# Cross-attention value products transposed, two heads in two column halves, and one batch's key sums parked in DRAM

## The chip, the cores and the metric

The kernel runs on one core of a Trainium2 chip. Five engines work side by side, each through its own list of instructions in order, and wait for one another through semaphores: TensorE (PE; its weight loads are listed apart as PEld), VectorE (DVE), ScalarE (ACT), GpSimd (POOL) and SyncE (SP), which here only starts transfers. The metric is device time in microseconds; lower is better.

## The reference, cut to what matters

One decoder layer with three parts, each added to the residual stream. x has 2 batches of 512 rows of width 256; the context has 2 batches of 1024 rows.

```
x = x + attn(layernorm(x))             # linear attention with kernel features, then an ELU feed-forward
x = x + xattn(layernorm(x), ctx)       # 16 query heads, one shared key head and value head of width 64
x = x + experts(layernorm(x))          # 8 heads choose 10 of 4096 experts each by product keys

# xattn, after both inputs are normed
sim  = einsum('bhid,bjd->bhij', q, k)  # k: one head for all 16 query heads, 1024 keys
attn = softmax(sim)
out  = einsum('bhij,bjd->bhid', attn, v)         # the value products
out  = out.reshape(b, n, 1024) @ Wo + (silu(gate) * h) @ Wff2
```

In attn each query feature is divided by its product with the sum of all key features of its batch: den = sum over m of qf[m] * (sum over n of kf[n, m]). That sum over n is the "key sums" of the change.

## The kernel before, in words

The 1024 rows of x are 8 tiles of 128 rows, tiles 0 to 3 of the first batch and 4 to 7 of the second. First come the loads and, for all tiles, keys and values of both attentions and the key sums (`ksum`, L96, one copy per batch, the same in all 128 partitions, written at L515). Then each engine has a loop over tiles, `turn_of(t, ...)`, that weaves three tiles together:

- the cross-attention of tile t, head by head, 16 heads;
- `before_heads(slot, t + 1)`: the linear attention and feed-forward of the next tile, cut into 16 slots, one behind each head (not in the last tile, `prepare` False);
- `choose(t - 1)` and `apply_experts(t - LAG, h)` (LAG = 2) on VectorE: choice of experts of the tile before, and dot products (L522) and weighted sums (L542) of gathered rows of the tile before that. Tiles 0 and 1 have less of this. GpSimd gathers the rows (L271) into a ring of 20, as VectorE gives them free (L546).

One head h, in order: TensorE writes the scores into ps[:, 0] (L913; each is split by contraction rows into two halves of 64 partitions, one for each 512 keys); VectorE takes their maximum (L652); ScalarE writes exp into `probs` and its sum into `den` (L360); TensorE turns probs in eight 128x128 transposes into ps[:, 2] (L797, called at L925); ScalarE copies that to `probsT` (L365); TensorE multiplies it with the values `vx` (L931): eight products per head, probsT as the weights (128 columns) and 64 columns of vx moving, accumulated into ps[:, 1, 64 columns of h]. Between the transposes of head h and its value product TensorE issues the scores of head h + 1 and the slot of `before_heads`. All `product` calls have line 777. A matrix product in float32 is two matmul instructions; a transpose is one.

After the 16th head, the stretch that this text calls the boundary:

- TensorE: the queries of the next tile (`queries`, L899), eight transposes of the normalised result into ps[:, 2] (L937), the output product with Wo and Wff2 into ps[:, 0] (L939, sixteen chunks, "y"), gate and hidden of the next feed-forward (`into_heads`), then the expert queries and scores.
- VectorE: reciprocal of den (L662), result ps[:, 1] times it into probs (L664), the last 10 weighted sums of its expert tile (L666), three copies (`commit`, L668), then the sum of y and the residual (L671), a layer norm, 10 dot products.
- ScalarE: the copy of the turned result into probsT (L374), the copy of the new queries (L341), whose halves are swapped by two transfers into `qT_swap`.

The order on every engine is written out by hand; there is no planner. SyncE loads the next tile's x (L223) after storing a finished one (L227).

## Time and profile before

| what | value |
|---|---|
| median of 3 runs | 1884.15 us (1883.59 to 1884.62) |
| profiled execution, its own time | 1881.57 us |
| its span, first to last instruction | 1879.8 us |
| PE / PEld / DVE / ACT / POOL busy | 67% / 50% / 68% / 28% / 34% |
| mean granted TensorE clock | 0.755 of full speed |

How to read it: a line names engine, line of the code, operation, output<-input, shape and count. "busy" of PE covers pipelined instructions, so durations of one overlap. "idle ... <-" or a bracket at the end of a row says how long the engine sat idle before the instruction and what released it.
In order of time: 0 to about 304 us loads, keys, values, key sums and the first tile's preparation; then eight tiles, of which tiles 2 to 6 take about 181 us each; from about 1650 us on only expert work of the last two tiles is left.

### The profile page before, as it was taken

To read this page: it belongs to the slowest core of one execution; us is meant where nothing else is said; L and a number is where in the kernel's file an instruction comes from. 1 tells how busy PE (TensorE), PEld (TensorE's weight loads), DVE (VectorE), ACT (ScalarE), POOL (GpSimd) and SP (SyncE) were. 2 spreads that over 40 slices of the span, in tenths; PEclk is the share of its full clock that TensorE was granted. 3 is DMA by queue.
4 is the path that set the end of the run, shared out by engine and by line. 5 is a ranking of instruction groups with operands and counts; after the bars stand their busy time and mean duration, and the time that the engine had idled before them with its cause. 6 is when DMAs were issued, how large, how long until landed. Compare 5 with 4: busy or idle time off the path is not lost.

```text
span 1879.8 us, 21590 instructions
## 1 busy us (share of the span) xinstructions
PE 1256.9 (67%) x6480; PEld 935.7 (50%) x6480; DVE 1285.7 (68%) x4727; ACT 531.1 (28%) x700; POOL 639.4 (34%) x658
## 2 busy tenths in 40 slices
PE   2788656988888677878786878678678878720000
PEld 2344434667667456646664665557455746510000
DVE  3443133353764898689869977896898788779666
ACT  1122111432332344224333433432344234400000
POOL 1000000000004444435353434344434444566675
PEclk9799877988888677867786879677877765765555
DMA  7001200000004333434353434335434444455665
GB/s 265 1 0 43 94 0 15 1 4 12 0 0 126 112 112 112 135 107 136 99 153 107 138 103 141 111 112 143 129 100 125 140 122 116 138 170 163 181 197 163
DMA packets 67286, 193.76 MB, mean 103 GB/s; under 512 B 11681, under 2 KB 23297, under 8 KB 66817
## 3 DMA queue, kind: packets, MB, share of 16 engines
q0 software_dynamic: 51536, 169.06, 31.4%
q1 hardware_dynamic: 14384, 19.60, 3.1%
q10 hardware_dynamic: 1280, 4.20, 0.9%
q14 instruction: 61, 0.49, 0.1%
q8 instruction: 25, 0.41, 0.1%
HBM read 187.57 MB, written 1.05 MB: 100 GB/s over the span
## 4 chain that ended last, share of the span: by engine, by line
DVE 42%; PE 29%; DVEq 10%; issue 8%; ACT 5%; POOL 4%; DMA 2%; ACTq 0%; POOLq 0%; SPq 0%
PE ps L777 21%; DVE region L522 9%; DVE acc L542 6%; DVE nmx L652 5%; DVEq L544 5%; PE ps L797 4%; DVEq L408 4%; POOL region L271 4%; PE ps L913 3%; DVE topi L697 2%; ACT T L360 2%; DVE T L689 2%; DVE top L693 2%; DVE besti L697 1%; DVE nwt L432 1%
## 5 line engine op out<-in xcount | busy, mean ns | idle before, releaser
L271 POOL DMA_INDIRECT region<-in_table,experts x640 | 633.7, 990 | 1053.3 <-issue 570.1
L797 PE MATMUL ps<-ident,T 128*128 128x128 f32 x1152 | 219.3, 353 | 250.4 <-ACT T L360 237.6
L777 PEld LDWEIGHTS ps<-vx,T 128*128 128x128 f32 x2048 | 301.5, 232 | 94.8 <-ACT T L365 86.2
L777 PE MATMUL ps<-vx,T 128*128 128x64 f32 x2048 | 311.8, 318 | 13.3 <-ACT T L365 12.6
L797 PEld LDWEIGHTS ps<-ident,T 128*128 128x128 f32 x1152 | 178.0, 185 | 280.7 <-ACT T L360 249.3
L522 DVE CUSTOM_DVE_ANT_0 region<-region,xc 128x256 f32<-128x256 f32 x640 | 233.4, 421 | 46.7 <-DMA region<-in_table,experts 38.3
L360 ACT ACTIVATE T<-ps,nmx 128x1024 f32<-128x1024 f32 x128 | 142.5, 1113 | 395.5 <-DVE nmx L652 395.4
L652 DVE TENSOR_REDUCE nmx<-ps 128x1 f32<-128x1024 f32 x128 | 156.5, 1223 | 100.0 <-PE ps L913 90.2
L913 PE MATMUL ps<-kT,T 64*128 64x512 f32 x512 | 211.1, 915 | 0.0
L365 ACT ACTIVATE T<-ps 128x1024 f32<-128x1024 f32 x128 | 131.0, 1023 | 209.2 <-PE ps L797 209.2
L542 DVE SCALAR_TENSOR_TENSOR acc<-region,hdot,acc 128x256 f32<-128x256 f32 x320 | 156.0, 488 | 24.0 <-issue 0.4
L542 DVE SCALAR_TENSOR_TENSOR out_buf<-region,hdot,out_buf 128x256 f32<-128x256 f32 x312 | 149.2, 478 | 0.1
L777 PE MATMUL ps<-T,xnT 128*128 128x512 f32 x192 | 93.2, 646 | 7.2 <-ACT xnT L294 7.2
L354 ACT ACTIVATE hdot<-hdot 128x10 f32<-128x10 f32 x64 | 13.5, 211 | 279.6 <-DVE hdot L522 279.4
L777 PE MATMUL ps<-w2ox,T 128*128 128x256 f32 x256 | 63.3, 403 | 13.8 <-ACT T L374 8.9
L913 PEld LDWEIGHTS ps<-kT,T 64*128 64x128 f32 x512 | 53.4, 256 | 33.3 <-issue 33.1
L777 PEld LDWEIGHTS ps<-T,xnT 128*128 128x128 f32 x192 | 39.2, 208 | 56.7 <-issue 47.5
L777 PEld LDWEIGHTS ps<-w2ox,T 128*128 128x128 f32 x256 | 50.0, 201 | 30.5 <-ACT T L374 11.0
L777 PEld LDWEIGHTS ps<-xnT,region 128*128 128x128 f32 x512 | 58.4, 192 | 0.4
L777 PE MATMUL ps<-xnT,region 128*128 128x128 f32 x512 | 58.5, 275 | 0.0
L354 ACT ACT_TABLE_LOAD x44 | 56.5, 1283 | 0.8
L260 POOL PARTITION_ALL_REDUCE rdn<-rdn x1 | 0.4, 380 | 163.2 <-DVE rdn L503 163.2
(176 smaller groups left out, 1550.2 us busy)
## 6 DMA issues: line engine op xcount, KB each, us to landing
region<-in_table,experts POOLq DMA_INDIRECT x640, 3.7
T<-T ACTq DMA_DIRECT2D x16, 256.0 KB, 5.2
w2ox<-in_ctx SPq DMA_DIRECT2D x1, 2048.0 KB, 11.3
region<-in_Wff SPq DMA_DIRECT2D x1, 2048.0 KB, 7.6
vecs<-in_vecs POOLq DMA_DIRECT2D x1, 1152.0 KB, 9.0
T<-in_x SPq DMA_DIRECT2D x1, 1024.0 KB, 5.8
region<-in_WkT SPq DMA_DIRECT2D x1, 1024.0 KB, 13.7
region<-in_WqT SPq DMA_DIRECT2D x1, 1024.0 KB, 11.8
```

The costliest lines, as they stand in the source:

```text
L271: pool.indirect_dma_start(rows[:, slot, :], None, a["table"], bass.IndirectOffsetOnAxis(experts[:, g * TOPK + i:g * TOPK + i + 1], 0)).the ...
L354: act.activation(glu[:, g * TOPK:(g + 1) * TOPK], hdot[:, g * TOPK:(g + 1) * TOPK], ACT.Gelu).then_inc(gelu_done, 1)
L360: act.activation(probs, ps[:, 0, :], ACT.Exp, bias=nmx[:, h:h + 1], accum_out=den[:, h:h + 1]).then_inc(p_sb, 1)
L365: act.activation(probsT, ps[:, 2, :], ACT.Copy).then_inc(pT_sb, 1)
L408: dve.drain()
L522: ins = dve.tensor_tensor_reduce(rows[:, slot, 0:D], rows[:, slot, 0:D], xc[:], 1.0, 0.0, ALU.mult, ALU.add, hdot[:, j:j + 1])
L542: dve.scalar_tensor_tensor(out=total, in0=up, scalar=weight, in1=total, op0=ALU.mult, op1=ALU.add)
L544: dve.drain()
L652: dve.tensor_reduce(nmx[:, h:h + 1], ps[:, 0, :], AX.X, ALU.max, negate=True).then_inc(s_max, 1)
L777: ins = pe.matmul(dst, lhsT, rhs, start=(n == 0), stop=(n == len(pairs) - 1))
L797: ins = pe.transpose(ps[:, slot, c * P:(c + 1) * P], src[:, c * P:(c + 1) * P], ident[:])
L913: ins = pe.matmul(ps[:, 0, n * 512:(n + 1) * 512], q[half, pair], kT[half, b * KC + 4 * n:b * KC + 4 * n + 4, :].rearrange("p c k -> p (c ...
```

## The change

- **Value products.** Heads are taken in pairs. The copy of the turned probs of an even head goes to `probsT` (T slot 1), that of an odd head to a second buffer, `probsT_odd` (T slot 5). Nothing is multiplied at the even head. At the odd head the weights are now 64 columns of vx and the moving data 128 columns of the turned probs; even head and odd head alternate chunk by chunk, one into PSUM partitions 0 to 63, the other into 64 to 127. The result lies transposed in ps[:, 1].
- **Normalising.** As the result is transposed, its factor 1/den must be spread along the rows: TensorE multiplies, for each head, the column rdn[:, h], repeated to 64 columns, as weights with the identity (128 columns) into ps[:, 2] (sixteen products, thirty-two matmul instructions, in place of eight transposes). ScalarE copies that into probs, and VectorE multiplies ps[:, 1] by it into probsT, which is then the weights of y.
- **Key sums.** `ksum` holds one batch. The second batch's sums go to score_buf, one row of it (4 KB) is sent to DRAM before the loop, and SyncE reads it back into all 128 partitions (512 KB) once the features of tile 3 are made. `qT_swap` gets a buffer of its own, as its place is now probsT_odd.

```
-        ksum = sb("ksum", [P, B, INNER])
+        ksum = sb("ksum", [P, INNER])
+        qT_swap = sb("qT_swap", [P, INNER])
+        ksum_later = nc.dram_tensor("ksum_later", (1, INNER), F32, kind="Internal").ap()
...
+        PT = (probsT, probsT_odd)
...
SyncE
             sp.dma_start(wff2, split(a["Wff2"])).then_inc(ld_late, 16)
+            sp.dma_start(ksum_later, score_buf[0:1, :]).then_inc(ksum_saved, 16)
+            sp.sem_inc(ksum_ok, 1)
             sp.sem_inc(out_free, FREE)
             sp.dma_start(x_in, x_rows[:, 0, :]).then_inc(ld_x, 16)
...
             with sp.Fori(1, LAG + 2) as t:
                 load_x(t)
+            sp.wait_ge(ksum_saved, 16)
+            sp.wait_ge(qf_ready, TPB)
+            sp.dma_start(ksum[:], ksum_later[0, :].partition_broadcast(P)).then_inc(ksum_in, 16)
+            sp.wait_ge(ksum_in, 16)
+            sp.sem_inc(ksum_ok, 1)
             with sp.Fori(LAG + 2, TILES) as t:
...
ScalarE
-                    act.activation(probsT, ps[:, 2, :], ACT.Copy).then_inc(pT_sb, 1)
+                    act.activation(PT[h % 2], ps[:, 2, :], ACT.Copy).then_inc(pT_sb, 1)
...
-                act.wait_ge(oT_ps, t + 1)
-                act.activation(probsT, ps[:, 2, :], ACT.Copy).then_inc(oT_sb, 1)
+                act.wait_ge(rT_ps, t + 1)
+                act.activation(probs, ps[:, 2, :], ACT.Copy).then_inc(rT_sb, 1)
...
VectorE
-                dve.tensor_copy(ksum[:, b, :], ps[:, 2 * b + 1, :]).then_inc(kv_sb, 1)
+                dve.tensor_copy(score_buf if b else ksum[:], ps[:, 2 * b + 1, :]).then_inc(kv_sb, 1)
...
+                    dve.wait_ge(ksum_ok, t // TPB + 1)
...
-                link(dve.reciprocal(rdn[:], den[:]))
-                dve.wait_ge(pv_ps, t * H + H)
-                dve.tensor_tensor(per_head(probs), per_head(ps[:, 1, :]), spread(rdn[:], DH), ALU.mult).then_inc(o_sb, 1)
+                dve.reciprocal(rdn[:], den[:]).then_inc(rdn_ready, 1)
+                dve.wait_ge(pv_ps, t * PAIRS + PAIRS)
+                dve.wait_ge(rT_sb, t + 1)
+                dve.tensor_tensor(probsT, ps[:, 1, :], probs, ALU.mult).then_inc(oT_sb, 1)
...
TensorE
                     pe.wait_ge(p_sb, t * H + (h + 1))
+                    if h % 2:
+                        pe.wait_ge(pT_sb, t * H + h)
                     turn(2, probs, KC).then_inc(pT_ps, 1)
...
-                    pe.wait_ge(pT_sb, t * H + (h + 1))
-                    product(ps[:, 1, h * DH:(h + 1) * DH],
-                            [(T[:, 1, k * P:(k + 1) * P], vx[:, b * KC + k, :]) for k in range(KC)]).then_inc(pv_ps, 1)
+                    if h % 2:
+                        pe.wait_ge(pT_sb, t * H + (h + 1))
+                        pair = slice((h // 2) * P, (h // 2 + 1) * P)
+                        for k in range(KC):
+                            for i in range(2):
+                                ins = pe.matmul(ps[i * DH:(i + 1) * DH, 1, pair], vx[:, b * KC + k, :],
+                                                PT[i][:, k * P:(k + 1) * P], start=(k == 0), stop=(k == KC - 1))
+                        ins.then_inc(pv_ps, 1)
                 if prepare:
                     queries(t + 1)
-                pe.wait_ge(o_sb, t + 1)
-                turn(2, probs, PAIRS).then_inc(oT_ps, 1)
+                pe.wait_ge(rdn_ready, t + 1)
+                for h in range(H):
+                    i = h % 2
+                    ins = pe.matmul(ps[i * DH:(i + 1) * DH, 2, (h // 2) * P:(h // 2 + 1) * P],
+                                    rdn[:, h:h + 1].to_broadcast([P, DH]), ident[:], start=True, stop=True)
+                ins.then_inc(rT_ps, 1)
                 pe.wait_ge(oT_sb, t + 1)
```

## Rows read from the trace of the kernel before

**Rows 1.** The page's chain that ended last: shares of the span by engine.

```profile
DVE 42%; PE 29%; DVEq 10%; issue 8%; ACT 5%; POOL 4%; DMA 2%; ACTq 0%; POOLq 0%; SPq 0%
```

**Rows 2.** Stretches: length, busy PE, PEld, DVE, ACT, POOL, clock, DMA, GB/s.

```profile
924.70:1105.60 180.90, 140.26 (x738) 107.00 (x738) 148.82 (x568) 65.14 (x84) 78.61 (x80) 0.75 0.43 121
1650.00:1880.00 230.00, 6.13 (x26) 5.13 (x26) 170.43 (x723) 7.50 (x21) 151.25 (x149) 0.52 0.61 173
```

**Rows 3.** Timeline, tile 3's boundary: start, length, instruction, [idle before it].

```profile
930.36 3.67 PE L777 MATMUL ps<-vx,T 128*128 128x64 f32 x16 [0.69 <-ACT T L365]
...
934.88 1.23 DVE L664 TENSOR_TENSOR T<-ps,rdn 128x1024 f32<-128x1024 f32 x1
...
935.11 6.10 PE L777 MATMUL ps<-xnT,wqx 128*128 128x128 f32 x32 [1.07 <-ACT xnT L337]
...
941.04 1.04 PE L797 MATMUL ps<-ident,T 128*128 128x128 f32 x8
...
942.12 1.02 ACT L374 ACTIVATE T<-ps 128x1024 f32<-128x1024 f32 x1 [7.07 <-PE ps L797]
942.18 0.20 DVE L630 COPY pk<-vecs 128x80 f32<-128x80 f32 x1
...
943.19 3.72 PE L777 MATMUL ps<-w2ox,T 128*128 128x256 f32 x16 [1.11 <-ACT T L374]
...
950.40 0.42 DVE L671 TENSOR_TENSOR vecs<-ps,xnT 128x256 f32<-128x256 f32 x1 [8.02 <-PE ps L777]
```

**Rows 4.** VectorE's waits from 924.7 to 1105.6 us: total, times, longest.

```profile
DVE nmx L652 <- PE ps L913: 3.6, 1, 3.6
```

**Rows 5.** Timeline, first batch: products of several shapes, twice with their loads (PEld).

```profile
255.32 3.68 PE L877 MATMUL ps<-T,kv 64*64 64x128 f32 x32 [1.20 <-ACT T L325]
...
336.05 3.70 PE L777 MATMUL ps<-gq,xnT 128*128 128x512 f32 x8
...
362.09 0.30 PEld L913 LDWEIGHTS ps<-kT,T 64*128 64x128 f32 x4 [0.17 <-issue]
362.09 1.13 PE L913 MATMUL ps<-kT,T 64*128 64x512 f32 x4
...
363.15 1.72 PEld L877 LDWEIGHTS ps<-T,kv 64*64 64x64 f32 x32 [0.76 <-issue]
363.15 1.97 PE L877 MATMUL ps<-T,kv 64*64 64x128 f32 x32
...
365.04 2.00 PE L777 MATMUL ps<-vx,T 128*128 128x64 f32 x16
```

**Rows 6.** VectorE's waits in tile 0, 318 to 460 us.

```profile
DVE nmx L652 <- PE ps L913: 39.8, 12, 5.3
```

**Rows 7.** Timeline: heads 4, 7 and 8 of tile 0, head 8 of tile 1.

```profile
343.47 1.22 DVE L652 TENSOR_REDUCE nmx<-ps 128x1 f32<-128x1024 f32 x1 [0.91 <-PE ps L913]
...
364.52 1.11 ACT L360 ACTIVATE T<-ps,nmx 128x1024 f32<-128x1024 f32 x1 [1.30 <-DVE nmx L652]
...
366.88 1.04 PE L797 MATMUL ps<-ident,T 128*128 128x128 f32 x8
...
369.03 1.23 DVE L652 TENSOR_REDUCE nmx<-ps 128x1 f32<-128x1024 f32 x1 [4.54 <-PE ps L913]
...
513.27 1.23 DVE L652 TENSOR_REDUCE nmx<-ps 128x1 f32<-128x1024 f32 x1 [2.67 <-PE ps L913]
```

**Rows 8.** Timeline, tile 7's boundary, TensorE.

```profile
1636.79 1.97 PE L797 MATMUL ps<-ident,T 128*128 128x128 f32 x8 [4.67 <-DVE T L664]
1639.87 5.26 PE L777 MATMUL ps<-w2ox,T 128*128 128x256 f32 x16 [1.11 <-ACT T L374]
```

**Rows 9.** Timeline, SyncE's issue of one load before the loop.

```profile
222.06 0.47 SPq L216 DMA_DIRECT2D region<-in_Wff  x1
```

**Rows 10.** Busy time by stretch, columns as in rows 2.

```profile
925.00:939.50 14.50, 10.91 (x49) 10.13 (x49) 13.60 (x43) 3.99 (x6) 2.97 (x3) 0.50 0.11 29
...
1561.80:1576.60 14.80, 14.80 (x56) 11.01 (x56) 13.95 (x70) 8.24 (x10) 8.33 (x9) 0.50 0.53 153
```

More of the change, by code:

```diff
@@ L119, in decoder_layer @@
         ctx_all = w2ox
-        probs, probsT, qT, uT, score_buf, qT_swap, pre_a, pre_b = (T[:, i, :] for i in range(8))
+        probs, probsT, qT, uT, score_buf, probsT_odd, pre_a, pre_b = (T[:, i, :] for i in range(8))
+        PT = (probsT, probsT_odd)
         mask_buf = score_buf
@@ L173, in decoder_layer @@
         xb_ready, xbT_ps, xbT_sb = sem("xb_ready"), sem("xbT_ps"), sem("xbT_sb")
-        q_swapped = sem("q_swapped")
+        q_swapped, ksum_saved, ksum_in, ksum_ok = (sem(n) for n in ("q_swapped", "ksum_saved", "ksum_in", "ksum_ok"))
         qx_ps, qx_sb, gate_ps, gate_tanh, gate_used, hid_ps, u_sb = (
@@ L178, in decoder_layer @@
             sem(n) for n in ("s_ps", "s_max", "p_sb", "pT_ps", "pT_sb", "pv_ps"))
-        o_sb, oT_ps, oT_sb, y_ps = sem("o_sb"), sem("oT_ps"), sem("oT_sb"), sem("y_ps")
+        rdn_ready, rT_ps, rT_sb, oT_sb, y_ps = (sem(n) for n in ("rdn_ready", "rT_ps", "rT_sb", "oT_sb", "y_ps"))
         xc_ready, xcT_ps, xcT_sb, qe_ps, qe_sb, sc_ps, sc_sb = (
@@ L388, in _ @@
             into_heads(0)
+            act.wait_ge(ksum_saved, 16)
             turn_of(0, True, False, False)
@@ L576, in before_heads @@
                     dve.wait_ge(q_exp, t + 1)
-                    link(dve.scalar_tensor_tensor(out=pre_a, in0=pre_b, scalar=EPS_KERN, in1=ksum[:, t // TPB, :],
+                    dve.wait_ge(ksum_ok, t // TPB + 1)
+                    link(dve.scalar_tensor_tensor(out=pre_a, in0=pre_b, scalar=EPS_KERN, in1=ksum[:],
                                                   op0=ALU.add, op1=ALU.mult))
```

## The prediction

> **What bounds the kernel now.** I read the chain of waits first. It ends in expert work and gives VectorE 42% and TensorE 29% [rows 1], so a saving on TensorE counts in some stages only. Busy time by stretch shows which. In a middle tile VectorE is busy 148.8 of 180.9 us, TensorE 140.3; after 1650 us TensorE has 6.1 us of work in 230 us, and the change touches nothing there [rows 2]. VectorE's waits come next. In the heads of a middle tile it never waits for scores, but for one wait of 3.6 us in the first head after the boundary [rows 4]. In tile 0, without expert work, it does so 12 times, 39.8 us in all [rows 6]. So the heads of tiles 2 to 6 are VectorE's, and TensorE's time there is covered; tile 0, and tile 1 in part, are shared. The timeline of a boundary shows the other place that counts: from the last head to the output sum VectorE has only 7.5 us of its own work (934.88 to 942.38), and then sits idle 8.02 us until y is done [rows 3]. Whatever lengthens the way from the queries to y lengthens every tile.
>
> **Value products.** Before, one head's product is sixteen instructions with full-width weights, 2.00 us at 2.4 GHz [rows 5] and 3.67 at 1.2 [rows 3]; two heads cost twice that. Now a pair is thirty-two instructions with 64 columns of weights and 128 moving. The nearest row is L877 in before's own linear attention: thirty-two instructions with 64x64 weights and 128 moving columns, alternating between the halves of PSUM as the new ones will, 1.97 us at 2.4 GHz and 3.68 at 1.2 [rows 5]. That is 60 ns for one. One alone can't be that fast: eight instructions with 512 moving columns take 3.70 us, some 430 ns each at least when one waits for the other, so 128 columns take 107 ns. Hence the halves in L877 run side by side; so do those of the scores, four times 512 columns in 1.13 us [rows 5]. But both of these also split the contraction rows; the new products split columns alone, and both halves read all 128 partitions. So the bounds for a pair are 1.97 us (side by side) and 32 x 0.107 = 3.4 us, with filling about 3.7 (one after the other). I take 1.97, the row with equal weight width, moving width and count. A pair then costs what one head cost: the even head's 2.0 us go, the odd head's stay.
>
> What lies on the path? The saved product stands behind an even head and ahead of the transposes of the odd one. It counts where these start late after their exp, and then only until VectorE has something to wait for. Tile 0, head 7: exp starts at 364.52, takes 1.11 and 0.19 for its sum, the transposes could start at 365.8 and do so at 366.88; VectorE then waits 4.54 us for the scores of head 8 [rows 7]. Gain 1.1 us. Head 3 starts late too, but VectorE waits only 0.91 us in head 4 [rows 7], as its preparation work fills the rest: gain 0.9. Tile 1 repeats head 7, with a wait of 2.67 us in head 8 [rows 7]: 1.1. In heads 11 and 13 the transposes are late as well, but VectorE's norm or ScalarE's exp of the feed-forward sets what follows: 0. Tiles 2 to 6: 0, by the missing waits. Tile 7: 0; there the late starts follow odd products, which stay. Sum: -3.1 us; bounds 0 and, were all seven late starts of tiles 0 and 1 to count with 2 us, -14.
>
> The extra wait ahead of an odd head's transposes is for a copy that ScalarE made before the exp that is waited for anyway: 0.
>
> **The boundary.** Before, VectorE scales the result at 934.88 while TensorE does the queries; then come eight transposes (1.04 us, start 941.04), ScalarE's copy (942.12, 1.02), and y at 943.19 [rows 3]. Now the queries are followed by thirty-two instructions that spread 1/den, again of L877's form, 1.97 us, so +0.95 at 2.4 GHz; then the same copy; and then VectorE's multiplication, which was hidden behind the queries and now stands between copy and y: 1.23 [rows 3]. With the same latencies this is +2.2 us. Bounds: +1.2 if the spreading were no longer than the transposes, +3.9 if its halves follow one another.
>
> VectorE gets a wait for the copy ahead of its multiplication, and behind it are queued the ten weighted sums and the commit that it used to do under queries and y. From the end of the multiplication (936.1) to the end of the commit (942.4) they take 6.3 us [rows 3]. Now they start at about 945.4 and end at 951.7, under y, which takes 7.2 us (943.19 to 950.40) and will end at 952.6. So they stay covered, by 0.9 us. What waits for them: GpSimd's second group of gathers, and the store and the load of x on SyncE behind it. The sums end some 9 us later, but neither the rows nor x are needed before the next tile's first scores. Both 0; if x came late, it would cost what it comes late.
>
> Seven boundaries have this form: 7 x 2.2 = 15.4. In the last tile there are no queries. There VectorE's reciprocal ends just before its multiplication, which precedes the transposes (1636.79, 1.97 us at 1.2 GHz) [rows 8]. The new order spreads at once (3.68 in place of 1.97), copies, and multiplies after it: the multiplication is moved, not added, +1.8. Together +17.2.
>
> **Key sums.** One small transfer more is issued ahead of the first load of x in the loop; one issue takes SyncE 0.47 us [rows 9], and VectorE waits for that load: +0.3, bounds 0 and 0.5. The read back starts in tile 2 and is needed in tile 3, about 180 us later; it is covered, unless it delays a gather once (0 to 2 us). ScalarE's wait for the saved row is long over when it comes.
>
> **Sum.** -3.1 + 17.2 + 0.3 = +14.4 us. On the profiled execution (1881.57 us, 1.77 more than its span) that is 1896.0; it lies 2.6 under the median, so the median comes to 1898.
>
> The Trainium skill, in TensorEngine Tiling (Array Packing), section Key Properties, says that a change of tiling mode, not just of tile, drains TensorE. Before switches mode for every scores product, and the first load after such a switch stands 0.17 us idle [rows 5]; this is all that the trace shows of a drain. With three more such switches between the last product and y, an estimate by that page would add 0.5 us to a boundary, 4 us in all, 1902.
>
> **Rivals.**
>
> *The column halves don't run side by side.* For: every row that shows it also splits the contraction rows. Against: sixteen loads and products with full-width weights overlap already. Price: +1.7 in the spreading at each of 8 boundaries, 13.6; the last pair's product 3.6 us longer at 1.2 GHz, ahead of the queries, less the 1.07 us that TensorE sits idle there in five tiles [rows 3]: 5 x 2.5 + 2 x 3.6 = 20; odd products 1.7 us longer in the heads of tiles 0 and 1, where some six count: 10. Time 1898 + 44 = 1942. The Trainium skill, in TensorE: Matmul & The Clock Gate, section The mechanism (Part 3), says that weight loads overlap with running matmuls only where the row groups differ; column halves share theirs. By it load (54 ns) and product would add up, which gives about the same 3.5 us for a pair. In before's value products loads and matmuls share all rows, and the sixteen take 125 ns each (2.00/16), little more than two half-width loads (2 x 54); so the trace speaks against it.
>
> *TensorE's clock drops at y.* TensorE now sits idle for copy and multiplication, about 2.4 us, before y, against 1.11. In tile 7 the idle time before the transposes was 4.67 us, the clock was down, and y's first half took 5.26 us in place of 3.72 [rows 3, 8]. At all seven boundaries with 1.5 to 2 us: +10 to 14, 1910.
>
> *TensorE's clock rises earlier: the faster side.* Before's products did not bring the clock up: it is 0.50 from 1561.8 to 1576.6 us although TensorE is busy throughout, and 0.50 from 925 to 939.5 [rows 10], so that the queries take 6.10 us [rows 3], where the same thirty-two full-width loads take 3.8 at 2.4 GHz (twice sixteen) [rows 5]. If the new pair product brings it up, the queries of five tiles save 2.3 each and those of tiles 0 and 1 some 1.7: -15; and in tile 7, where the clock is low, about three heads in which VectorE waits for scores save 1.9 each: -5. Time 1898 - 20 = 1878. It decides once it saves more than the 14.4 us of the sum. Against: the last pair is one product of 3.7 us with a pause behind it in five tiles, and the even heads now leave TensorE idle.
>
> **How the numbers follow.** A measurement of this kernel can't tell less than 0.2% (3.8 us) from no change. Forecast 1898, chance 0.60, own range 1888 to 1905, of which 0.03 lies within 0.2%. Halves one after the other: 0.12. Clock lower at y: 0.09. Clock up earlier: 0.19, of which 0.14 is faster by more than 0.2% and 0.05 no change. So faster 0.14, same 0.08, slower 0.78. The range 1880 to 1925 leaves out the 0.12 above and some 0.07 below.
>
> **What would show it.** A pair's product: thirty-two instructions in 1.9 to 2.0 us at 2.4 GHz; 3.4 or more means one after the other. At a middle boundary: y some 4.2 us after the queries' end (now 2.0), idle time of VectorE ahead of its multiplication about 9 us and ahead of the output sum about 1, and the tile about 183 us. If middle tiles stay at 181 us or fall, the boundary step is wrong; if tile 0 and 1 together lose more than 4 us in their heads, the step on the late starts is.

## The result, and the profile after

The changed kernel takes 1908.65 us (median of 4 executions, 1904.99 to 1909.49), the kernel before 1883.87 beside it: a ratio of 1.013, 95% interval 1.0113 to 1.0148. That is 24.8 us slower; the forecast was 14.4 slower. The two profiled executions stand 27.7 us apart (spans 1907.5 and 1879.8), and it is this difference that is taken apart below.

The shares of the chain hardly move against [rows 1]; this is the page of the changed kernel:

```profile
DVE 43%; PE 28%; DVEq 10%; issue 8%; ACT 5%; POOL 4%; DMA 1%; SPq 0%; ACTq 0%; POOLq 0%
```

A middle tile now has a period of 184.3 us, against 180.9 in [rows 2]. Busy time in one such stretch of the changed kernel, columns as in [rows 2]:

```profile
940.00:1124.30 184.30, 119.00 (x760) 83.95 (x760) 148.79 (x568) 65.18 (x85) 78.60 (x80) 0.79 0.42 119
```

TensorE is busy 21 us less and VectorE exactly as long (148.8), and yet the tile is 3.4 us longer. So the saved products were covered, and what was added was not. Tile 3's boundary in the changed kernel, to be laid beside [rows 3] (start, length, instruction, idle time before it):

```profile
944.01 3.68 PE L951 MATMUL ps<-T,vx 128*64 128x128 f32 x32 [0.69 <-ACT T L376]
...
948.22 0.24 DVE L675 RECIPROCAL rdn<-den 128x16 f32<-128x16 f32 x1
...
948.76 5.33 PE L791 MATMUL ps<-xnT,wqx 128*128 128x128 f32 x32 [1.07 <-ACT xnT L348]
...
954.02 1.97 PE L960 MATMUL ps<-ident,rdn 128*64 128x128 f32 x32
...
956.04 1.02 ACT L385 ACTIVATE T<-ps 128x1024 f32<-128x1024 f32 x1 [7.33 <-PE ps L960]
...
957.17 1.23 DVE L678 TENSOR_TENSOR T<-ps,T 128x1024 f32<-128x1024 f32 x1 [8.70 <-ACT T L385]
...
958.45 5.41 PE L791 MATMUL ps<-w2ox,T 128*128 128x256 f32 x16 [2.46 <-DVE T L678]
...
963.69 3.62 PE L791 MATMUL ps<-region,T 128*128 128x256 f32 x16
...
964.47 0.20 DVE L643 COPY pk<-vecs 128x80 f32<-128x80 f32 x1
...
967.35 0.42 DVE L685 TENSOR_TENSOR vecs<-ps,xnT 128x256 f32<-128x256 f32 x1 [2.68 <-PE ps L791]
```

Three things are to be seen. The new way (spreading, copy, multiplication) stands between the queries' end at 954.1 and y at 958.45: 4.36 us where tile 3 had 1.98 before, by the same reckoning [rows 3]. The first half of y takes 5.41 us; it was 3.72. And the queries take 5.33; they were 6.10. Busy time of the changed kernel in short stretches from there on says why y is longer; the granted clock is the third figure from each row's end:

```profile
957.00:958.40 1.40, 0.00 (x0) 0.00 (x0) 1.23 (x2) 0.97 (x2) 1.09 (x2) 1.00 0.70 187
958.40:960.00 1.60, 1.55 (x4) 1.30 (x5) 1.45 (x5) 0.00 (x0) 1.29 (x2) 0.61 0.79 215
960.00:961.00 1.00, 1.00 (x4) 0.75 (x3) 0.93 (x3) 0.00 (x0) 0.70 (x2) 0.50 1.08 242
961.00:962.00 1.00, 1.00 (x4) 0.81 (x3) 0.93 (x4) 0.00 (x0) 0.49 (x1) 0.50 0.90 258
962.00:963.00 1.00, 1.00 (x5) 0.84 (x5) 0.93 (x3) 0.00 (x0) 0.00 (x0) 0.92 1.12 262
```

TensorE has stood idle for 2.46 us at full clock, and just after it starts y the clock is at half (0.50, 1.2 GHz) for about 3 us.

VectorE's three longest waits in the same middle tile (total, times, longest). The first is new; the wait for scores was 3.6 in [rows 4], and the one for y 8.02 in [rows 3]:

```profile
DVE T L678 <- ACT T L385: 8.7, 1, 8.7
DVE nmx L665 <- PE ps L927: 3.2, 1, 3.2
DVE vecs L685 <- PE ps L791: 2.7, 1, 2.7
```

With the starts of the head maxima and of y in each tile, the 27.7 us can be laid out in full. "Boundary" is from the maximum of head 15 to that of the next tile's head 0 (in tile 7 to the output sum):

| us, after less before | tile 0 | 1 | 2 | 3 | 4 | 5 | 6 | 7 | sum |
|---|---|---|---|---|---|---|---|---|---|
| heads | +2.5 | +2.1 | +1.5 | +0.3 | +0.5 | +0.1 | +0.4 | -1.2 | +6.0 |
| boundary | +1.5 | +1.4 | +3.0 | +2.9 | +3.3 | +3.2 | +3.2 | +1.9 | +20.4 |

The sums are those of the unrounded times. With 1.4 us by which the first head starts later, and 0.1 less behind tile 7's output sum, this makes 27.7. Within the boundaries: the way from the queries' end to y +2.37 in each of seven and +1.8 in tile 7, together +18.4; y +1.7 in each of tiles 2 to 6 and +0.1 in tile 7, +8.6; the queries shorter by 0.7 to 1.1 in all seven, -6.0; the rest -0.6.

### The profile page after: what moved, and what is told of

The parts are those of the page before. It is cut to its first block, busy times and chain, and to the rows that moved or that the text cites. A ratio compares the mean times of both kernels' runs of the same rounds, so it can differ in the third digit from the quotient of the medians.

```text
span 1907.5 us, 22052 instructions
## 1 busy us (share of the span) xinstructions
PE 1117.7 (59%) x6672; PEld 775.0 (41%) x6672; DVE 1285.5 (67%) x4727; ACT 531.0 (28%) x700; POOL 637.3 (33%) x658
## 3 DMA queue, kind: packets, MB, share of 16 engines
HBM read 188.09 MB, written 1.05 MB: 99 GB/s over the span
## 4 chain that ended last, share of the span: by engine, by line
DVE 43%; PE 28%; DVEq 10%; issue 8%; ACT 5%; POOL 4%; DMA 1%; SPq 0%; ACTq 0%; POOLq 0%
PE ps L791 19%; DVE region L534 9%; DVE acc L554 5%; DVE nmx L665 5%; DVEq L556 5%; DVEq L420 4%; POOL region L282 4%; PE ps L811 3%; PE ps L927 3%; DVE topi L711 2%; ACT T L371 2%; DVE T L703 2%; DVE top L707 2%; DVE besti L711 1%; DVE nwt L444 1%
## 5 line engine op out<-in xcount | busy, mean ns | idle before, releaser
L811 PE MATMUL ps<-ident,T 128*128 128x128 f32 x1088 | 209.5, 355 | 407.3 <-ACT T L371 399.0
L811 PEld LDWEIGHTS ps<-ident,T 128*128 128x128 f32 x1088 | 166.9, 183 | 486.3 <-ACT T L371 457.2
L927 PE MATMUL ps<-kT,T 64*128 64x512 f32 x256 | 206.0, 897 | 0.0
L927 PE MATMUL ps<-kT,qT_swap 64*128 64x512 f32 x256 | 205.9, 896 | 0.0
L951 PEld LDWEIGHTS ps<-T,vx 128*64 128x64 f32 x2048 | 131.3, 156 | 59.9 <-ACT T L376 49.2
L951 PE MATMUL ps<-T,vx 128*64 128x128 f32 x2048 | 148.0, 305 | 12.2 <-ACT T L376 11.6
L791 PE MATMUL ps<-w2ox,T 128*128 128x256 f32 x256 | 77.9, 471 | 24.6 <-DVE T L678 19.7
L791 PEld LDWEIGHTS ps<-w2ox,T 128*128 128x128 f32 x256 | 60.2, 241 | 46.5 <-DVE T L678 21.8
L791 PEld LDWEIGHTS ps<-T,xnT 128*128 128x128 f32 x192 | 39.4, 209 | 57.5 <-issue 48.2
L678 DVE TENSOR_TENSOR T<-ps,T 128x1024 f32<-128x1024 f32 x8 | 9.8, 1225 | 76.4 <-ACT T L385 76.4
```

Source lines behind the costliest of these rows:

```text
L791: ins = pe.matmul(dst, lhsT, rhs, start=(n == 0), stop=(n == len(pairs) - 1))
L811: ins = pe.transpose(ps[:, slot, c * P:(c + 1) * P], src[:, c * P:(c + 1) * P], ident[:])
L927: ins = pe.matmul(ps[:, 0, n * 512:(n + 1) * 512], q[half, pair], kT[half, b * KC + 4 * n:b * KC + 4 * n + 4, :].rearrange("p c k -> p (c ...
L951: ins = pe.matmul(ps[i * DH:(i + 1) * DH, 1, pair], vx[:, b * KC + k, :], PT[i][:, k * P:(k + 1) * P], start=(k == 0), stop=(k == KC - 1))
```

## The experiments

Each edit is shown against the kernel named. All ratios are to the kernel before, run beside it on the same chip.

**The spreading ahead of the queries (against the changed kernel).**

```diff
-                if prepare:
-                    queries(t + 1)
-
                 pe.wait_ge(rdn_ready, t + 1)
                 for h in range(H):
...
                 ins.then_inc(rT_ps, 1)
+                if prepare:
+                    queries(t + 1)
                 pe.wait_ge(oT_sb, t + 1)
```

> After, with one step moved: TensorE spreads 1/den ahead of the next tile's queries instead of behind them. Theory (the gap ahead of y is what costs: copy and multiplication stand alone between the spreading and y, 4.35 us from the queries' end to y, and in tiles 2 to 6 y then runs its first half in 5.4 instead of 3.7 us because the clock has fallen): copy and multiplication now lie under the queries, y starts within 0.5 us of the queries' end, takes 7.2 us in all tiles, and the boundary of a middle tile falls from 43.3 to about 40.5 us; in all about 18 to 20 us less, some 1889. Rival (the boundary is long because VectorE sits idle ahead of its multiplication and does its ten sums late): the sums are still late, so y's end would not be what VectorE waits for and the tile gains under 1 us, some 1903.

Measured: 1874.6 us (1868.32 to 1878.09), ratio 0.9945 (0.9923 to 0.9967): 34 us under the changed kernel, and under the kernel before. Tile 3's boundary:

```profile
934.98 1.97 PE L957 MATMUL ps<-ident,rdn 128*64 128x128 f32 x32 [0.85 <-DVE rdn L675]
...
936.88 3.84 PE L791 MATMUL ps<-xnT,wqx 128*128 128x128 f32 x32
...
938.13 1.23 DVE L678 TENSOR_TENSOR T<-ps,T 128x1024 f32<-128x1024 f32 x1 [3.20 <-ACT T L385]
...
940.55 3.62 PE L791 MATMUL ps<-w2ox,T 128*128 128x256 f32 x16
...
947.66 0.42 DVE L685 TENSOR_TENSOR vecs<-ps,xnT 128x256 f32<-128x256 f32 x1 [1.81 <-PE ps L791]
```

Copy and multiplication now lie under the queries, TensorE goes from the spreading through the queries into y without a pause, the queries take 3.84 us and y 3.62 for its first half. The middle boundaries are 37.1 to 39.1 us long where the changed kernel has 43.3 and the kernel before 40.0 to 40.4. The gain is more than the 18 to 20 us expected, and the middle boundaries are shorter than the 40.5 us expected, as the queries too now run at the high clock, which the expectation left out. So the order at the boundary, not the transposed product, is what makes the change lose there.

**TensorE kept at work while it waits for the multiplication (against the changed kernel).** Sixteen transposes of the identity into columns of PSUM that nothing reads:

```diff
                 ins.then_inc(rT_ps, 1)
+                for n in range(16):
+                    pe.transpose(ps[:, 0, 512 + (n % 4) * P:512 + (n % 4 + 1) * P], ident[:], ident[:])
                 pe.wait_ge(oT_sb, t + 1)
```

> After, with sixteen transposes of the identity (about 1.9 us, into a part of ps that nobody reads) behind the spreading, in the time in which TensorE otherwise waits for copy and multiplication. Theory (y is long in tiles 2 to 6 because TensorE's clock falls in that idle time): y takes 7.2 us instead of 8.9 in all five, the start of y stays, in all 8 to 9 us less, some 1900. Rival (y is long since it shares memory or time with the gathers and VectorE's sums, which now run beside it): y stays at 8.9 us, no change, some 1908.

Measured: 1894.18 us (1890.66 to 1898.18), ratio 1.0067 (1.0045 to 1.0088), 14.5 under the changed kernel. Tile 3's boundary, with the filling on the first line, and the clock over y:

```profile
951.05 1.97 PE L964 MATMUL ps<-ident 128*128 128x128 f32 x16
...
953.58 3.72 PE L791 MATMUL ps<-w2ox,T 128*128 128x256 f32 x16 [0.56 <-DVE T L678]
```

```profile
953.50:958.00 4.50, 4.42 (x21) 3.91 (x22) 4.13 (x12) 0.00 (x0) 2.52 (x3) 1.00 0.96 241
```

The way from the queries to y is as long as in the changed kernel, the work on the path is the same, and y's first half takes 3.72 us in every tile, also in tile 7 (5.26 before), with the clock at 1.00 in the stretch shown. This shows that the pause, by way of the clock, is what lengthened y. The rest of the gain, more than expected, is in the queries of tiles 4 to 6, which here take 3.84 us in place of 5.36 to 5.40.

**Each head by itself, still in its own half of the columns (against the changed kernel).**

```diff
-                    if h % 2:
-                        pe.wait_ge(pT_sb, t * H + (h + 1))
...
-                        for k in range(KC):
-                            for i in range(2):
+                    pe.wait_ge(pT_sb, t * H + (h + 1))
+                    i, pair = h % 2, slice((h // 2) * P, (h // 2 + 1) * P)
+                    for k in range(KC):
...
+                    if h % 2:
                         ins.then_inc(pv_ps, 1)
```

> After, but each head multiplies its own column half behind its own transposes, sixteen instructions each, so that nothing runs side by side and TensorE works at every head again; spreading and boundary stay. Theory (the heads of tiles 0 to 2 became 2.5, 2.0 and 1.5 us longer since TensorE, idle at even heads, lost its clock there): they come back to within 0.7 us of before, in all about 5 us less, some 1903, although the value products take 1.75 us for each head instead of 1.97 for two. Rival (they became longer because the pair's product comes later or is itself longer): they grow further, by about the 1.75 us of a second product per pair where TensorE is late (some six heads), +8, some 1917.

Measured: 1897.24 us (1892.02 to 1901.4), ratio 1.0083 (1.0062 to 1.0104), 11 under the changed kernel, although TensorE has twice the product time: one head's sixteen instructions take as long as the pair's thirty-two. The changed kernel's pair in tile 0:

```profile
336.49 1.97 PE L951 MATMUL ps<-T,vx 128*64 128x128 f32 x32
```

One head of this version in tile 0:

```profile
331.15 1.96 PE L949 MATMUL ps<-T,vx 128*64 128x128 f32 x16
```

The heads of tile 0 are 97.8 us long (changed 103.0, before 100.5), those of tile 1 107.4 (111.0 and 109.0). The first 100 us from tile 0's first maximum (columns as in [rows 2]) show the clock that goes with it. The kernel before:

```profile
318.50:418.50 100.00, 87.48 (x539) 64.70 (x540) 43.36 (x84) 38.67 (x52) 0.00 (x0) 0.91 0.00 1
```

The changed kernel:

```profile
319.90:419.90 100.00, 76.64 (x526) 51.07 (x528) 41.32 (x76) 38.41 (x52) 0.00 (x0) 0.86 0.00 1
```

Each head by itself:

```profile
317.00:417.00 100.00, 85.48 (x544) 59.92 (x544) 44.98 (x86) 39.67 (x53) 0.00 (x0) 0.97 0.01 2
```

In these three rows the kernel that gives TensorE the least to do has the lowest clock. Tiles 0 and 1 fall below the kernel before (2.7 and 1.6 us), where the expectation had them within 0.7 us of it. Tile 2's heads stay at 142.2 (changed 142.1, before 140.6), so that part of the expectation was missed and this run doesn't explain them.

**The two halves in turn (against the changed kernel).**

```diff
-                        for k in range(KC):
-                            for i in range(2):
+                        for i in range(2):
+                            for k in range(KC):
```

> After, with the pair's thirty-two instructions in another order: all chunks of the even head (one column half), then all of the odd head (the other half). Theory (the halves run side by side only where neighbouring instructions use different halves): the pair takes about 3.5 us at 2.4 GHz instead of 1.97, 7 at 1.2 instead of 3.68; boundaries +2.5 us in five tiles and +3.4 in two, late odd heads of tiles 0 and 1 some +10; in all about +25, some 1933. Rival (the pair is short because of the narrow weights, not because two products run at once): the pair stays at 2.0 us and the time at 1908.

Measured: 1905.89 us (1903.1 to 1908.52), ratio 1.0124 (1.0105 to 1.0144). That is the changed kernel's time within the noise (the intervals overlap), where 25 us more were expected. The price of the product itself is as expected:

```profile
331.75 3.33 PE L951 MATMUL ps<-T,vx 128*64 128x128 f32 x32
```

3.33 us in place of 1.97, with the same instructions in another order: halves that alternate do run side by side, and halves that follow one another don't. The Trainium skill, in TensorE: Matmul & The Clock Gate, section The mechanism (Part 3), says that a weight load overlaps with a running matmul only where the row groups differ; both halves here read all 128 rows, and two products in the time of one (1.97 against 1.96 alone) are more than that rule would let one expect. But the kernel's time does not follow the product's length. Heads of tiles 0 and 1 lose 4.0 and 3.2 us and their boundaries 2.3 and 3.0, while the queries behind the longer product take 3.84 us in all tiles, middle boundaries are 0.8 to 1.5 us shorter and middle heads up to 2.8.

This run also shows that the pause ahead of y does not cost the same each time. In tile 0 of the changed kernel y follows the same pause at the high clock:

```profile
440.74 3.72 PE L791 MATMUL ps<-w2ox,T 128*128 128x256 f32 x16 [2.45 <-DVE T L678]
```

With the halves in turn the clock falls there too (0.50 from 442.8 to 445 us):

```profile
441.25 5.41 PE L791 MATMUL ps<-w2ox,T 128*128 128x256 f32 x16 [2.45 <-DVE T L678]
```

**Both of the good edits together: spreading first, each head by itself.**

> The two edits of the earlier runs together: 1/den spread ahead of the queries, and each head multiplies its own column half behind its own transposes. Theory (boundary and heads lose separately, the one by the place of the multiplication, the other by TensorE's idle even heads): the gains add, boundaries of about 37.5 us as in the first run and heads of tiles 0 and 1 of about 98 and 107.5 us, some 1874.6 - 10 = 1865. Rival (the clock at the boundary came from the pair product, which raised it ahead of the spreading): with single products the spreading runs at 1.2 GHz in all tiles, boundaries of 39 us and more, some 1873.

Measured: 1865.33 us (1863.46 to 1869.32), ratio 0.9934 (0.9914 to 0.9955), 43 under the changed kernel. The gains add as expected (some 1865): four of the five middle boundaries are 37.1 us long and that of tile 4 39.4, the heads of tiles 0 and 1 99.5 and 107.2.

**More work for TensorE ahead of the last head's transposes (against that version, and against the kernel before).** Twelve transposes of the identity into unread columns, the same in both:

```diff
+                    if h == H - 1:
+                        for n in range(12):
+                            pe.transpose(ps[:, 3, 512 + (n % 4) * P:512 + (n % 4 + 1) * P], ident[:], ident[:])
...
                     turn(2, probs, KC).then_inc(pT_ps, 1)
```

> The run before (spreading first, heads alone) with twelve transposes of the identity ahead of the transposes of head 15, where TensorE waits for exp. Theory (TensorE's clock at the boundary depends on what it does just ahead): transposes, product and spreading of the last head run at 2.4 GHz, boundaries 36 to 37 us in all tiles, 1 to 2 us less each, some 10 less than without. Rival (the last head is VectorE's and ScalarE's up to the reciprocal, TensorE's speed there hides): no change to 3 us either way.

> Before, with twelve transposes of the identity ahead of the transposes of head 15, nothing else. Theory (before lost time to the clock as well: the queries take 6.1 us in five tiles, and 3.84 where the clock is up): queries of 3.8 to 4.5 us, 1.5 to 2.3 less in five to seven tiles, 8 to 14 us less in all, some 1873. Rival (the twelve transposes themselves delay head 15 by what they bring): 1880 to 1886.

Measured: 1867.97 us (1867.32 to 1872.45) in the first, ratio 0.995 (0.993 to 0.997), no gain where some 10 us were looked for; 1876.27 (1873.47 to 1880.68) in the second, ratio 0.9983 (0.9973 to 0.9994), a gain of 3 us where 8 or more were looked for. In both, the boundaries of tiles 0 and 1 shorten (in the first by 2.7 and 2.8 us, in the second by 2.5 and 1.8); in the middle tiles the second has before's queries (6.1 to 6.4 us), and the first has boundaries that are 2.6 to 2.7 us longer in tiles 3, 5 and 6. So the work put ahead has the queries at the high clock in tiles 0 and 1 (3.79 us in the second, 5.35 and 5.54 in the kernel before), and not in tiles 3 to 6; why it differs from tile to tile these runs do not show.

**The key-sum part alone (against the kernel before): sums in DRAM, swapped queries in a buffer of their own, products and boundary untouched.**

```diff
-        ksum = sb("ksum", [P, B, INNER])
+        ksum = sb("ksum", [P, INNER])
+        qT_swap = sb("qT_swap", [P, INNER])
+        ksum_later = nc.dram_tensor("ksum_later", (1, INNER), F32, kind="Internal").ap()
...
+            sp.dma_start(ksum_later, score_buf[0:1, :]).then_inc(ksum_saved, 16)
...
+                    dve.wait_ge(ksum_ok, t // TPB + 1)
```

> Before, with the second batch's key sums in DRAM and the own buffer for the swapped queries, and nothing else of the change. Theory (this part is covered): within 2 us of before, VectorE's wait for the first x of the loop 11.0 us as before, some 1884. Rival (the transfer ahead of x, or the read back beside the gathers, delays): +1.4, the distance by which the first head of the changed kernel started later, or more.

Measured: 1892.81 us (1889.99 to 1895.95) against 1879.52, ratio 1.0079 (1.0057 to 1.0101): 13 us by the medians and 15 by the ratio (11 to 19) for a part that was costed at 0.3. Its profile is 9 us longer. The boundaries sum to 1 us less than before's; the heads are 5.9 us longer in tile 0, 1.2 to 1.9 in tiles 2, 3, 4 and 6. TensorE at head 10 of tile 0 in this version:

```profile
382.11 3.51 PE L789 MATMUL ps<-vx,T 128*128 128x64 f32 x16
385.41 1.91 PE L809 MATMUL ps<-ident,T 128*128 128x128 f32 x8
```

And in the kernel before:

```profile
384.06 1.90 PE L777 MATMUL ps<-vx,T 128*128 128x64 f32 x16
...
386.42 1.09 PE L797 MATMUL ps<-ident,T 128*128 128x128 f32 x8 [0.47 <-ACT T L360]
```

The same instructions, in the same order, at the low clock. No wait for a transfer shows beside them, and the transfers come out as the prediction had them: the write's issue takes SyncE 2.67 us, but the load of x behind it then takes 0.40 where it took 2.96 before, and reckoned from the load ahead of both (its issue ends at 223.06 here, 222.53 before) it is out only 0.2 us later. The read back is issued at 656.71, in tile 2, and lands after 3.5 us. SyncE's issues in this version, and below them the one of before:

```profile
223.10 2.67 SPq L220 DMA_DIRECT2D ksum_later<-T  x1
225.96 0.40 SPq L224 DMA_DIRECT2D xn<-in_x  x1
...
656.71 0.33 SPq L240 DMA_DIRECT2D ksum<-ksum_later  x1
```

```profile
222.66 2.96 SPq L219 DMA_DIRECT2D xn<-in_x  x1
```

**The way through DRAM without the buffer (against the run before): the swapped queries back in their slot.**

```diff
-        qT_swap = sb("qT_swap", [P, INNER])
...
-        probs, probsT, qT, uT, score_buf, T_free, pre_a, pre_b = (T[:, i, :] for i in range(8))
+        probs, probsT, qT, uT, score_buf, qT_swap, pre_a, pre_b = (T[:, i, :] for i in range(8))
```

> The kernel before with the second batch's key sums in DRAM, and nothing else: the swapped queries stay in their slot of T, where the run with the key-sum part alone had given them a buffer of their own. That run was 13 us above the kernel before (1892.8 against 1879.5), and by its profile the boundaries between the tiles had not grown: the heads had, 5.9 us in tile 0 and 1.2 to 1.9 us in tiles 2, 3, 4 and 6. Theory one: the way through DRAM costs it (the wait on a register's value in every tile, the transfers, ScalarE's wait); then this run is at 1890 to 1896 as well. Theory two: the buffer of its own costs it, where the scores read their queries; then this run is at 1878 to 1882. Theory three: nothing in that part is slow by itself, its small displacements only move the places in the heads at which TensorE's clock falls; then this run may stand anywhere within some 12 us of the kernel before, its boundaries within 1 us of before's, and what differs is in the heads, at products and scores of cold duration.

Measured: 1894.37 us (1885.97 to 1901.89, 7 executions) against 1882.2, ratio 1.0049 (1.0034 to 1.0065). That is 12 us by the medians and 9 by the ratio (6 to 12). The cost is there without the buffer, so the buffer is not what makes it. The profiled execution is the slowest of the seven (1901.89): heads of tile 0 107.4 us, of tiles 2 to 6 142.4 to 142.6 (before 140.5 to 140.9). In its first 100 us the clock is lower than in any row above, and TensorE is busy longer with fewer instructions:

```profile
321.00:421.00 100.00, 88.98 (x516) 65.93 (x516) 38.31 (x60) 36.47 (x49) 0.00 (x0) 0.84 0.00 1
```

**A plain delay (against the kernel before): the first maximum of tile 0 taken three times.**

```diff
+                    if not choosing and h == 0:
+                        for _ in range(2):
+                            link(dve.tensor_reduce(nmx[:, h:h + 1], ps[:, 0, :], AX.X, ALU.max, negate=True))
```

> The kernel before with the maximum of head 0 of tile 0 taken three times in place of once: 2 x 1.22 us of VectorE work more at one place ahead of all heads, on the path, and nothing else. If a delay is only a delay, the time is 2.5 us above the kernel before (1882), and each later tile has before's durations within 0.5 us. If small displacements move where TensorE's clock falls in the heads, the time differs from that by several us on either side, and the heads of tile 0 or of some middle tile are 1 to 6 us longer or shorter than before's (100.5 in tile 0, 140.5 to 140.9 in the middle tiles).

Measured: 1883.69 us (1881.63 to 1887.03) against 1882.2, ratio 1.0009 (1.0 to 1.0019). Heads of tile 0 101.0, of the middle tiles 140.5 to 140.7. The kernel loses no more than the 2.5 us of the delay; the theory that any small displacement costs several us falls, at this place at least.

**The wait on the register's value alone (against the kernel before).**

```diff
+            sp.sem_inc(ksum_ok, 1)
+            sp.sem_inc(ksum_ok, 1)
...
+                    dve.wait_ge(ksum_ok, t // TPB + 1)
```

> The kernel before with one part of the key-sum move alone: VectorE waits in every tile for the semaphore against the tile's register, and SyncE has raised it to its final value in the prologue; both batches' sums stay in SBUF, nothing is written to DRAM or read back. The whole key-sum move costs 9 to 13 us, and its cost is in the heads of tile 0 (+6 to +7 us) and of the middle tiles (+1.2 to +1.9 each), ahead of the read back as well as after it, so that the transfer at the batch's end is not what costs it. If the wait on a register's value is the cost, this run is at 1889 to 1895, tile 0's heads at 106 to 107 us. If it is the write to DRAM in the prologue, ScalarE's wait for it or the smaller buffer, this run is at 1879 to 1885, tile 0's heads at 100 to 101 and the middle ones at 140.5 to 140.9.

Measured: 1882.47 us (1880.04 to 1889.28) against 1879.88, ratio 1.002 (1.0008 to 1.0032). Heads of tile 0 100.6, of the middle tiles 140.3 to 140.7; only tile 1 is longer (111.9 against 109.0), by about what the whole run loses. In the run with the key-sum part alone it is other heads that are longer, and tile 1's are not (108.8). So the wait by itself does not make that part's cost.

**Spreading first and each head by itself, with the key sums left as they were (against the version with both edits).** The lines of the key-sum part go back to those of the kernel before. One buffer of turned probabilities does, as each head's product has read it before the next copy.

```diff
-        PT = (probsT, probsT_odd)
...
-                    act.activation(PT[h % 2], ps[:, 2, :], ACT.Copy).then_inc(pT_sb, 1)
+                    act.activation(probsT, ps[:, 2, :], ACT.Copy).then_inc(pT_sb, 1)
```

> The best version so far (spreading ahead of the queries, each head with its own half of the columns) without the key-sum part: both batches' sums stay in SBUF, the swapped queries in their slot, and one buffer of turned probabilities does, since each head's product has read it before the next head's copy. If the way through DRAM costs 13 us, it is at 1852, 13 us below the 1865 of the version with that part. If that part costs nothing by itself, it is at 1860 to 1870. Either way it should be under both the kernel before and the changed one.

Measured: 1860.97 us (1856.61 to 1866.09) against 1882.2, ratio 0.9889 (0.9863 to 0.9916): the best of all, 1.1% under the kernel before. Against the version with the key-sum part the median is 4.4 us lower and the ratio 0.0045, some 8 us; the intervals of the ratios just touch, so a cost of that part is likely here too, and whether it is smaller than in the kernel before can't be told. A middle tile of it, columns as above:

```profile
772.70:950.50 177.80, 127.25 (x760) 93.72 (x760) 149.13 (x568) 65.30 (x85) 78.70 (x80) 0.88 0.43 124
```

3 us less than [rows 2] with VectorE's work unchanged, and the clock at 0.88 where [rows 2] have 0.75.

## Why the prediction was right in its direction and too small

**What came as predicted.** The pair's product takes 1.97 us at 2.4 GHz and 3.68 at 1.2, the row of L877 that was taken for it [rows 5]. The way from queries to y grew by 2.37 us (2.2 forecast) and by 1.8 in tile 7 (1.8 forecast). VectorE waits 8.70 us ahead of its multiplication (about 9 forecast). Its sums and commit stay under y: the output sum would have waited 0.99 us had y kept its length (0.9 forecast), and waits 2.68 because y is 1.69 longer. So the mechanism behind the largest term, a multiplication that was hidden and now stands on the path of every tile, is the right one, and the first experiment shows that taking it off the path again turns the loss into a gain.

**Where the sum fell short.** In the profiles the change costs 27.7 us, 13.3 more than the sum of 14.4. The boundaries account for 3.2 of this (20.4 against 17.2), the heads for 9.1 (+6.0 against -3.1); the rest is the later start of the first head.

**The boundary's sum left out y's clock.** It priced y at its old 7.2 us and kept the drop of the clock as a rival at 0.09, for all seven boundaries. It came in five, at 1.7 us each, 8.6 in all with tile 7; tiles 0 and 1 kept y at 7.2. The profile of before had the sign of it: a pause of 4.67 us in tile 7 and a first half of y of 5.26 us [rows 8]. The step that failed here is the price of y: the sum lengthened the pause ahead of y from 1.11 to 2.46 us and then priced the work behind the pause at the clock from before it. On the other side the queries became 6.0 us shorter, the faster rival's mechanism at a third of its price in the middle tiles (0.8 us, not 2.3). The two cancel for the most part, and neither was in the sum.

**The heads: -3.1 forecast, +6.0 measured.** This is the term that missed by most: tiles 0 and 1 gave +4.6 in place of -3.1, tiles 2 to 6 +2.7 in place of 0, tile 7 -1.2 in place of 0. The late starts did go. In head 7 of tile 0 the transposes start 0.05 us after ScalarE has the sum of exp (368.72 after 368.67), where they were 1.1 us late, and the wait in head 8 falls from 4.54 [rows 7] to 3.49. But an even head now leaves TensorE without a product, and its clock is down when it goes on: at head 1 of tile 0 the transposes take 1.97 us, in the kernel before 1.05. In the changed kernel:

```profile
327.75 1.97 PE L811 MATMUL ps<-ident,T 128*128 128x128 f32 x8 [1.94 <-ACT T L371]
```

VectorE's waits in tile 0's heads alone, before and then changed, show 2.2 of the 2.5 us: fewer waits for scores, but longer ones ([rows 6] reach on to the next tile's first head and have one more), and a longer one for ScalarE in the preparation of the next tile.

```profile
DVE nmx L652 <- PE ps L913: 36.6, 11, 5.3
DVE hid L567 <- ACT T L319: 3.5, 1, 3.5
```

```profile
DVE nmx L665 <- PE ps L927: 37.6, 9, 5.4
DVE hid L579 <- ACT T L330: 4.7, 1, 4.7
```

Tiles 0 and 1 lose 4.6 us together, and the prediction said that over 4 would show the step on the late starts wrong. What failed is that it priced the even head's product as time saved, at an unchanged clock. The run with each head by itself shows that the idle even heads cost this: the product's time is spent again, the key-sum part stays in, and tiles 0 and 1 are 5.2 and 3.6 us shorter. Whether the pairs would lose as much without the key-sum part was not run, and for tile 2's +1.5 no cause is shown.

**The key sums: +0.3 forecast; alone, 12 to 13 us by the medians.** Both of its transfers are hidden as the prediction argued, and the load of x is issued 0.3 us later in the changed kernel (3.39 us from the end of the load ahead of it to the end of its issue, 3.09 before). The cost has another form, the same instructions at the low clock in the heads of tile 0 and of the middle tiles. Two runs have it, with and without the buffer of its own; the register wait alone costs some 3 us, in another tile, and a plain delay costs no more than it delays. The smaller `ksum` moves what lies behind it in SBUF only in the run without the buffer; with it, the two tiles together have the old one's 8 KB a partition and nothing behind them moves, so this is not the cause either. What is left is the write ahead of x, ScalarE's wait for it, the read back, which comes too late to be the cause in tile 0, and VectorE's read of the sums, now at a fixed address in place of one that the tile's register gives. These weren't tried one by one, and why one of them should change the clock's course is open. Nor can the part's share in the changed kernel be told: beside the other two edits it costs 4.4 us by the medians, alone 12 to 13, and the changed kernel's heads are 6.0 us longer from all causes together.

**The rivals.** The halves run side by side, so the first did not come; but 30 of the 44 us of its price, those for the products, were wrong as well, since the run with its products' halves in turn is no slower than the changed kernel (the spreading, 13.6 of the 44, still alternates there). The second came in part. That the time lies beside its 1910 is luck, as it is reached by another sum: +18.4 at the boundaries' way, +8.6 for y, -6.0 for the queries, -0.6 beside them, +6.0 in the heads, and 1.4 by which the first head starts later. The first head's start differs by up to 6 us among all these kernels (315.0 to 319.9, in one 321.0), so this last term is not put down to the change.

The Trainium skill, in TensorEngine Tiling (Array Packing), section Key Properties, has TensorE drained at each change of tiling mode. The 0.5 us more a boundary that the prediction estimated from this isn't seen: the spreading starts with no idle time behind the queries (954.02), and the whole way is 0.2 us over the forecast.

## What to carry to other kernels

Ask of each edit on TensorE's side not only how much work it takes away, but where it leaves the engine idle and what runs just behind that pause; price that work at both clocks. Where a chain of small steps (product, copy, multiplication) must run between two pieces of TensorE's work, put independent TensorE work under it: here the queries moved behind the spreading turned 25 us of loss into 9 of gain. A part that seems to move only storage deserves a run of its own before it is counted as free.

## What the runs showed of the hardware that was not expected

- Less work for TensorE went with a lower clock and a longer time: busy 76.64 us of tile 0's first 100 us it had a granted clock of 0.86, busy 85.48 us one of 0.97, and the heads with more work were 5.2 us shorter.
- A pause of 2.46 us at full clock was followed by some 3 us at 0.50 at the start of y in the middle tiles; with 0.56 us of pause y stayed at 1.00. In tiles 0 and 1 of the changed kernel the same pause cost nothing (3.72 us), with the halves in turn it cost 1.69 us there as well. The Trainium skill, in TensorE: Matmul & The Clock Gate, section Loop structure matters more than you think, has a VectorE copy out of PSUM between groups of matmuls as harmless where the next matmuls follow at once. The run with the spreading first agrees: with the queries under copy and multiplication y's first half takes 3.62 us, and in its tile 7, which has no queries to put there, 5.41.
- Column halves that alternate instruction by instruction cost one half's time (thirty-two in 1.97 us, sixteen in 1.96); one half after the other costs 3.33.
- The key-sum part adds no visible wait, and yet it moved the clock's course in the heads and cost 12 to 13 us by the medians, in two kernels; its cause stays open.
- The middle tiles' time does not follow TensorE's work. From one output sum to the next a tile takes 180.9 us with TensorE busy 140.2 us (the kernel before), 130.3 (the version with both edits and the twelve transposes) or 119.7 (one of the last tiles of the run that keeps TensorE at work), and 184.3 us with 128.0 (each head by itself) or 119.0 (the changed kernel). So a time saved at one place of a tile can come back at another; why the tile settles at these lengths no run here shows.
